# A selective scan in two passes per tile: g from TensorE into PSUM, exponentials in an SBUF ring, C and the softplus sums on GpSimd

## The edit

A tile goes in two passes of 32 units: the odd directions (1, 3), then the even ones (0, 2). For each image, pass and n, a table in DRAM holds eight 128 x 128 blocks with B on their diagonals; the tables are wiped with zeros in the stage before, and the diagonals are written in 4-byte elements in the first two tiles. TensorE multiplies the transposed dtu with a table and so writes g to PSUM. The exponentials go to a ring of eight SBUF tiles, where the scan's result replaces them. The sum over the two directions of a pass is taken from PSUM to `prod` by ScalarE, multiplied with C by GpSimd, and transposed back by TensorE: 32 products per tile instead of 16. The first pass's sum is turned to (h, w) order by ScalarE and added again. GpSimd forms the sums of the softplus.

```diff
-    PR = 12
+    PR = 8
+    TR = 4
+    DIRECTIONS = ((1, 3), (0, 2))
...
-        dA = [a.ps(f"dA{i}", [P, L]) for i in range(2)]
+        work = [a.ps(f"work{i}", [P, L]) for i in range(2)]
...
+            def make_g(q, h, n, c):
...
+                for m in range(BLOCKS):
+                    mm = pe.matmul(work[c][:, m * P:(m + 1) * P], dtu_t[:, DIRECTIONS[h][c], m * P:(m + 1) * P],
+                                   table[:, n % TR, m * P:(m + 1) * P], start=True, stop=True, skip_group_check=True)
+                mm.then_inc(g_made, 1)
+
+            def add_up(p, c):
+                flipped(states, ring[:, (2 * p + c) % RING], c == 0, c == 1).then_inc(h_used, 1)
...
+                        for p in range(NS):
+                            nxt = (q, h, p + 1) if p + 1 < NS else (q + 1, 1 - h, 0)
+                            lent = p in STEPS_AT or p in FLIP_AT
+                            pe.wait_ge(scanned, scanned_at(q, p, 0))
+                            make_g(*nxt, 0)
+
+                            pe.wait_ge(taken, taken_at(q, p - 1))
+                            if p in STEPS_AT:
...
+                                steps(DIRECTIONS[1 - h][c])
+                            if p in FLIP_AT:
...
+                                flip_dtu(c)
+                            if not lent:
+                                add_up(p, 0)
...
+                                for n in PRODUCTS_AT[p]:
+                                    add_product(q, n, n == 0 and h == 0)
+                            pe.wait_ge(scanned, scanned_at(q, p, 1))
+                            make_g(*nxt, 1)
...
+                            add_up(p, 1)
...
+            def take_sum(q, n):
+                act.wait_ge(h_used, used_at(q, n, 1))
+                act.wait_ge(p_done, added_at(q, n - PR))
+                act.activation(prod[:, n % PR], states[:], ACT.Identity).then_inc(taken, 1)
...
+            def times_c(q, n, c):
+                pool.wait_ge(taken, taken_at(q, n))
+                pool.tensor_tensor(blocks(prod[:, n % PR]), blocks(prod[:, n % PR]),
+                                   c.unsqueeze(2).to_broadcast([P, BLOCKS, P]),
+                                   ALU.mult).then_inc(times_done, 1)
...
+            def recur(q, p, c):
+                back = slice(L - 1, None, -1) if c else slice(0, L)
+                here, there = ring[:, (2 * p + c) % RING, back], work[c][:, back]
+                v.wait_ge(exp_ready, q * PU + (2 * p + c + 1 + 1))
+                v.wait_ge(g_made, q * PU + (2 * p + c + 1 + 1))
+                v.tensor_tensor_scan(here, here, there, 0.0, ALU.mult, ALU.add).then_inc(scanned, 1)
```

More of the change, by code:

```diff
@@ L314, in _, with scan @@
                                                        tapped if t < 8 else conv_done, 1)
-def scan(nc, sems, ident_in, w_dt, params, xc_dram, xdbl_dram, y_dram):
-    U = NK * NS
+def scan(nc, sems, ident_in, w_dt, params, xc_dram, xdbl_dram, tables, y_dram):
+    PU = 2 * NS
     RING = 8
-    HC = 2
-    PR = 12
+    AHEAD = RING // 2 - 1
+    PR = 8
+    TR = 4
     BLOCKS = L // P
[L336 to L351, removed]
+    DIRECTIONS = ((1, 3), (0, 2))
+    STEPS_AT = (1, 3)
+    DECAY_AT = (2, 4)
+    PLUS_AT = (3, 5)
+    CORRECT_AT = (4, 6)
+    LOG_AT = 7
+    COMBINE_AT = (8, 9)
+    DELTA_AT = (8, 10)
+    DTU_AT = (9, 11)
+    FLIP_AT = (10, 13)
+    Y_AT = 3
+    SKIP_AT = 4
+    A_AT = 8
+    DIAG_AT = 8
+    KEEP_AT = 13
+    PRODUCTS_AT = ((-3,), (-2,), (-1,), (), (), (0,), (1, 2), (3,), (4, 5), (6,), (7,), (8,), (9,), (10,), (11,), (12,))
+    USED = RING
+    ADDED = PR - 2
     def turned(ap):
@@ L406, in place, with scanned_at, used_at, taken_at @@
             return t % TILES // JT, t % JT
+        def scanned_at(q, p, c):
+            return q * PU + (2 * p + c + 1 + USED)
+        def used_at(q, p, c):
+            return q * PU + (2 * p + c + 1 + USED)
+        def taken_at(q, p):
+            return q * NS + (p + 3)
+        def times_at(q, p):
+            return q * NS + (p + 4)
+        def added_at(q, p):
+            return q * NS + (p + 4 + ADDED)
         @block.sync
@@ L421, in load_steps, with table_of, fill_diagonal, load_table @@
                 sp.dma_start(wdt[0:RK], w_dt[j]).then_inc(steps_loaded, 16)
[L423 to L428, removed]
+            def table_of(b, h, n):
+                return tables[(b * 2 + h) * NS + n]
+            def fill_diagonal(b, h, n):
+                whole = table_of(b, h, n).rearrange("p c -> (p c)")
+                row = xdbl_dram[RK + n, b, :]
+                there = [[L + 1, P], [P, BLOCKS]]
+                here = [[1, P], [P, BLOCKS]]
+                if h == 0:
+                    there = [[H * (L + 1), P // H], [L + 1, H], [P, BLOCKS]]
+                    here = [[1, P // H], [W, H], [P // H, BLOCKS]]
+                sp.dma_start(bass.AP(whole.tensor, whole.offset, there), bass.AP(row.tensor, row.offset, here),
+                             allow_slow_non_contiguous=True).then_inc(diagonals, 16)
+            def load_table(m):
+                b = place(m // PU)[0]
+                sp.dma_start(table[:, m % TR], table_of(b, m // NS % 2, m % NS)).then_inc(table_loaded[m % TR], 16)
+            FIRST = TR + 1
             sp.dma_start(ident[:], ident_in).then_inc(const_loaded, 16)
@@ L434, in _ @@
             for b in range(NB):
[L435 to L448, removed]
+                sp.dma_start(prod[0:NS, b], xdbl_dram[RK + NS:XR, b, :]).then_inc(const_loaded, 16)
@@ new lines, in _ @@
+            for m in range(FIRST):
+                fill_diagonal(0, m // NS, m % NS)
+            sp.sem_inc(y_stored, 16)
+            sp.wait_ge(diagonals, 16 * FIRST)
+            for m in range(TR):
+                load_table(m)
+            for q in range(2 * TILES):
+                t = q // 2
+                for p in range(NS):
+                    m = q * NS + p
+                    sp.wait_ge(g_made, q * PU + 2 * p + 2 + 1)
+                    if t == 0:
+                        sp.wait_ge(diagonals, 16 * min(m + FIRST, PU))
+                    elif t == JT - 1:
+                        sp.wait_ge(diagonals, 16 * NB * PU)
+                    if m + TR <= TILES * PU:
+                        load_table(m + TR)
+                    if t == 0 and m + FIRST < PU:
+                        fill_diagonal(0, (m + FIRST) // NS, (m + FIRST) % NS)
+                    if t == 1:
+                        fill_diagonal(1, m // NS % 2, m % NS)
+                    if q % 2 == 0 and p == 5:
+                        sp.wait_ge(y_evac, q + 1)
@@ L456, in _ @@
[L456 to L460, removed]
+                        sp.wait_ge(skipped, t + 1)
+                        sp.wait_ge(dtu_ready, 2 * q + 4)
+                        load_channels(t + 1)
+            sp.wait_ge(y_evac, 2 * TILES + 1)
             sp.dma_start(y_dram[TILES], yt[:]).then_inc(y_stored, 16)
@@ L480, in steps, with flip_dtu, add_product @@
             def steps(k):
[L481 to L500, removed]
+                halves(states, wdt[:, k, :], xd, True, True).then_inc(dts_ready, 1)
+            def flip_dtu(c):
+                flipped(states, dtu[:, c], True, True).then_inc(dtu_flipped, 1)
+            def make_g(q, h, n, c):
+                if n == 0:
+                    pe.wait_ge(dtu_turned, q * 2 + (c + 1))
+                if c == 0:
+                    pe.wait_ge(table_loaded[n % TR], q * (16 * NS // TR) + 16 * (n // TR + 1))
+                for m in range(BLOCKS):
[4 more added lines that the diff above has]
+                flipped(states, ring[:, (2 * p + c) % RING], c == 0, c == 1).then_inc(h_used, 1)
+            def add_product(q, n, first):
+                pe.wait_ge(times_done, times_at(q, n))
+                flipped(ysum, prod[:, n % PR], first, n % NS == NS - 1).then_inc(p_done, 1)
+            pe.sem_inc(g_made, 1)
             pe.sem_inc(h_used, USED)
@@ L504, in _ @@
             pe.sem_inc(skipped, 1)
[L505 to L508, removed]
+            pe.wait_ge(wiped, 4)
+            pe.wait_ge(const_loaded, 16 * (NB + 1))
+            pe.wait_ge(c_ready, NB)
+            for i, out in enumerate((work[0], work[1], states, ysum)):
                 for m in range(BLOCKS):
-                    mm = pe.transpose(dA[b][:, m * P:(m + 1) * P], prod[:, b, m * P:(m + 1) * P], ident[:])
+                    mm = pe.transpose(out[:, m * P:(m + 1) * P], prod[:, i, m * P:(m + 1) * P], ident[:])
             mm.then_inc(c_turned, 1)
+            pe.wait_ge(c_ready, 3 * NB)
+            flipped(ysum, prod[:, PR - 3], True, False)
             pe.wait_ge(steps_loaded, 32)
[L513 to L522, removed]
-                    add_term(i, k, 0)
-            pe.wait_ge(delta_ready, NK)
+            for c in range(2):
+                if c:
+                    pe.wait_ge(raw, c)
+                steps(DIRECTIONS[0][c])
+            for c in range(2):
+                pe.wait_ge(raw, 2)
+                if c:
```

(228 more changed lines are left out.)

275 lines of the change are left out of this document (74 added, 201 removed).

## The program it belongs to

```python
dts = jnp.einsum('bkrl,kdr->bkdl', x_dbl[:, :, :R], dt_projs_weight)
Bs = x_dbl[:, :, R:R + N]
Cs = x_dbl[:, :, R + N:]
delta = jax.nn.softplus(dts + dt_projs_bias[None, :, :, None])
A = -jnp.exp(A_logs).reshape(K, DI, N)
...
def step(h, inp):
    ut, dt, bt, ct = inp
    dA = jnp.exp(dt[..., None] * A)
    h = dA * h + (dt * ut)[..., None] * bt[:, :, None, :]
    y = jnp.sum(h * ct[:, :, None, :], axis=-1)
    return (h, y)
...
out_y = out_y + Ds.reshape(K, DI)[None, :, :, None] * xs
y = out_y[:, 0] + inv_y[:, 0] + wh_y + invwh_y
```

## Where the time went without the edit

| what | value |
|---|---|
| median of 3 runs (lowest to highest) | 7976.38 us (7973.68 to 7988.94) |
| profiled execution, its time | 7976.43 us |
| profiled execution, its span | 7974.6 us |
| granted TensorE clock, mean | 0.925 of full |
| TensorE matmul busy | 6539.4 us (82%) |
| VectorE busy | 5707.2 us (72%) |
| ScalarE busy | 4472.4 us (56%) |
| GpSimd busy | 4241.2 us (53%) |

### One profiled run, no edit

The page is one execution under the profiler, slowest core; times in us unless marked ns, Lnnn a source line. Parts: engine busy times, 40 slices in busy tenths (PEclk is TensorE's granted clock), DMA queues, the critical chain, the costliest instruction groups (busy, mean ns, idle before and its releaser), DMA issues. The chain is left out here.

```text
span 7974.6 us, 82976 instructions
## 1 busy us (share of the span) xinstructions
PE 6539.4 (82%) x27725; PEld 3974.6 (50%) x27762; DVE 5707.2 (72%) x4670; ACT 4472.4 (56%) x4663; POOL 4241.2 (53%) x1818
## 2 busy tenths in 40 slices
PE   8997777777777777777777777989778889799998
PEld 3434565555555555555655554434344434345554
DVE  5545999999999999999999996421399479303551
ACT  1116777777777777777777773201388345103550
POOL 0005999999989999998999993100000058100000
PEclk9998998889999898998989898999899989899999
DMA  2121111111111111111111113101311100122112
GB/s 85 61 74 42 56 59 56 58 59 59 57 56 59 56 57 60 60 56 56 61 53 61 58 56 135 63 21 42 42 32 30 44 4 0 41 71 67 46 41 75
DMA packets 192738, 432.98 MB, mean 54 GB/s; under 512 B 70635, under 2 KB 75243, under 8 KB 192188
## 3 DMA queue, kind: packets, MB, share of 16 engines
q1 hardware_dynamic: 192396, 428.64, 16.6%
HBM read 341.15 MB, written 87.43 MB: 54 GB/s over the span
## 5 line engine op out<-in xcount | busy, mean ns | idle before, releaser
L700 POOL TENSOR_TENSOR scan_g<-scan_b_row,scan_dtu 128x1024 f32<-128x1024 f32 x1536 | 3590.8, 2379 | 338.6 <-PE scan_states L475 325.3
L711 DVE TENSOR_TENSOR_SCAN scan_dA<-scan_dA,scan_g 128x1024 f32<-128x1024 f32 x768 | 1758.3, 2289 | 206.4 <-ACT scan_dA L636 203.6
L636 ACT ACTIVATE scan_dA<-scan_delta,scan_a_par 128x1024 f32<-128x1024 f32 x1536 | 1702.8, 1117 | 310.4 <-DVE scan_g L711 286.3
L711 DVE TENSOR_TENSOR_SCAN scan_g<-scan_dA,scan_g 128x1024 f32<-128x1024 f32 x768 | 1743.4, 2270 | 96.7 <-ACT scan_dA L636 96.7
L475 PE MATMUL scan_states<-scan_ident,scan_g 128*128 128x128 f32 x6144 | 974.2, 310 | 816.9 <-DVE scan_prod L717 805.8
L475 PEld LDWEIGHTS scan_states<-scan_ident,scan_g 128*128 128x128 f32 x6144 | 823.6, 162 | 1084.3 <-issue 1057.6
L475 PE MATMUL scan_states<-scan_ident,scan_back 128*128 128x128 f32 x6144 | 947.8, 305 | 168.4 <-ACT scan_back L597 164.8
L597 ACT ACTIVATE scan_back<-scan_dA 128x1024 f32<-128x1024 f32 x769 | 786.4, 1023 | 517.3 <-DVE scan_dA L711 514.7
L475 PEld LDWEIGHTS scan_states<-scan_ident,scan_back 128*128 128x128 f32 x6144 | 810.8, 158 | 407.4 <-ACT scan_back L597 298.8
L690 POOL TENSOR_TENSOR scan_dtu<-scan_delta,scan_xc 128x1024 f32<-128x1024 f32 x96 | 252.5, 2630 | 675.3 <-ACT scan_delta L594 670.6
L1500 DVE TENSOR_REDUCE att_top<-att_ps_s 128x1 f32<-128x1024 f32 x320 | 390.7, 1221 | 245.7 <-PE att_ps_s L1401 212.0
(11 more groups left out here) (196 smaller groups left out, 8469.3 us busy)
## 6 DMA issues: line engine op xcount, KB each, us to landing
scan_b_row<-xdbl_dram SPq DMA_DIRECT2D x384, 512.0 KB, 3.6
scan_xc<-xc_dram SPq DMA_DIRECT2D x25, 512.0 KB, 3.2
y_dram<-scan_yt SPq DMA_DIRECT2D x25, 512.0 KB, 5.5
z_dram<-pin_zt SPq DMA_DIRECT2D x24, 512.0 KB, 2.7
xc_dram<-pin_xc SPq DMA_DIRECT2D x24, 512.0 KB, 4.0
out_y<-y_dram SPq DMA_DIRECT2D x4, 3072.0 KB, 11.1
out_z<-z_dram SPq DMA_DIRECT2D x4, 3072.0 KB, 12.4
proj_o<-o SPq DMA_DIRECT2D x8, 1536.0 KB, 6.6
```

What stands on the lines that cost most here:

```text
L636: act.activation(dA[i % 2][:], delta[:, s, k], ACT.Exp, scale=a_par[:, s, k * NS + n:k * NS + n + 1]).then_inc(exp_ready, 1)
L700: pool.tensor_tensor(turned(unit) if k % 2 else plain(unit), plain(b_row[:, n % 2]), plain(dtu[:, k]), ALU.mult).then_inc(g_ready, 1)
L711: v.tensor_tensor_scan(x if k % 2 else y, x, y, 0.0, ALU.mult, ALU.add).then_inc(scanned, 1)
```

## Forecast, written ahead of the run

TensorE was to become the bound, 208 us per tile against 174: 7976 + 820 for TensorE's excess + 170 for waits, imperfect hiding and clock + 80 for diagonals and wiping = 9046, so 9050 us, range 8750 to 9600.

## Measured

Slower: a run takes 13.6% more time than it did.

| what | before | after |
|---|---|---|
| median of 4 runs (lowest to highest) | 7975.03 us (7971.42 to 7988.94) | 9065.75 us (9059.54 to 9067.75) |
| ratio, 95% interval | | 1.1363 (1.1343 to 1.1382) |
| span of the profiled execution | 7974.6 us | 9057.8 us |
| granted TensorE clock, mean over the span | 0.925 | 0.977 |

The account below looks back on a forecast made before the run.

Parts of the forecast that it names:

- VectorE as the bound before, TensorE after: In the scan's tiles, VectorE sets the pace before at about 174 us; TensorE becomes the bound after, 34 us per tile more.
- the prediction's 3,721 us of 3,920: Time that VectorE's scans and products were said to fill in the profiled stretch of the scan before the change.
- TensorE's 208 us per tile from rates of start to start: TensorE's work per tile: g 110 us, states 56, products 28, steps 7, flips 3.5, skip with carried half sum 3.4.
- 7 us per tile for waits, imperfect hiding and a clock below full: Allowance in each scan tile, including waits where the PSUM tile of states is lent for steps; 170 us in all.
- 80 us for diagonals and wiping: Scattering the diagonals with 4-byte elements in the first two tiles and wiping the tables adds some 80 us.
- ScalarE and GpSimd below the bound: Per scan tile, GpSimd needs 135 us (56 operations at about 2.4 us), ScalarE about 130 us, below or near VectorE's 146.
- The way to the other side: If a g costs only 0.87 us, like eight transposes, the kernel takes about 7500 us; chance of ending faster 0.04.
- TensorE's 153 us: TensorE's need per tile if a g costs 0.87 us, under the 174 us per tile of the kernel before.

## Looking back

### Why the prediction was right

The main cause is the g on TensorE. The kernel before took 174.2 us per tile and was paced by VectorE, as its trace reads, with about 146 us of scans and 19 us of products. The change took the products off VectorE, but gave TensorE 64 g per tile (the input term of the recurrence, made as a matmul with a diagonal), each of eight f32 matmuls of 128 columns, 1.78 us from start to start, 114 us in all. TensorE is then busy 97% of the scan, and a tile takes 220.1 us. With g made from the upper halves as bf16, 0.46 us each, the kernel took 8093 us instead of 9066 us. With half the positions left out of every scan it took 9067 us, no change, so VectorE and its loop are not the bound. With 96 of the 256 transposes of a tile's products left out it took 8834 us, and the 231.5 us saved are 92% of the time of those transposes (10.5 us per tile, 251 us).

The Trainium skill, FP8 and Floating Point Precision, section TensorE Precision Notes, says that true FP32 goes through the array in four passes; the trace agrees, with 1.78 us in f32 against 0.46 us in bf16, 3.9 times.

Point by point:

- VectorE as the bound before, TensorE after: right for the kernel after, by the three runs above. For the kernel before it is read from the trace alone, and the prediction's 3,721 us of 3,920 adds up groups whose records overlap: VectorE was busy 3664 us, with GpSimd close behind at 3604 us. VectorE's busy time after is 148.0 us per tile (3362 us in 5000, at 220.1 per tile), against 146 us forecast for the scans alone.
- TensorE's 208 us per tile from rates of start to start: nearly right. At the rates after it is 64 x 1.78 + 64 x 0.875 + 32 x 0.875 + 14 = 212 us. The g is 0.06 us longer than reckoned from matmuls of 512 columns, 4 us per tile, so its weight loads stay hidden but for that at most, as the sum assumed. Busy time alone would have misled: it counts the overlapping ends of short groups and the stretches at the lower clock, and the trace before shows about 156 ns per transpose by busy time, but 109 ns from start to start in a stretch at the full clock.
- 7 us per tile for waits, imperfect hiding and a clock below full: measured 220.1 - 212 = 8 us. Of these TensorE waits 2.0 us for ScalarE's reads of the steps and 1.9 us for its copies. About 3 us more come from the place where the loop over two tiles starts over, at which TensorE stands still for some 4 us and then runs at the lower clock; the prediction did not name it.
- 80 us for diagonals and wiping: wrong, and the one term that was clearly off. The first matmul of the steps starts 19 us later than before (621.5 against 602.4 us), which bounds what the wiping and the first diagonals cost. Even so the recurrence starts 23 us earlier than before: only two directions of the softplus come ahead of it and not four, and from those steps to the first scan it is 44 us and not 86 us. The tiles in which diagonals are written are no longer than the rest: the first two intervals between fillings of the store tile are 217.1 and 224.1 us, the next two 217.1 and 223.5 us. So outside the tiles the sum had 80 us more than before, and the kernel took some 20 us less. The error was hidden by the 4 us per tile of TensorE's work and the 1 us of waits that were missing, 24 x 5 = 120 us. That 9050 us came so close to 9066 us is partly luck: errors of about 100 us either way cancel.
- ScalarE and GpSimd below the bound: right, at 129.3 and 114.2 us per tile. GpSimd was put at 135 us; its operations with a broadcast operand took 1.90 us and not 2.4 us.
- The way to the other side, that a g at the cost of eight transposes would give about 7500 us: wrong. With a g of 0.46 us, below those 0.87 us, the kernel took 8093 us, 1.4% slower than before. The step that failed took the busiest engine's sum as the time; it even left out the 7 and 80 us of the prediction's own sum, with which TensorE's 153 us would have given about 7720 us. Four times per tile the one PSUM tile `states` is lent to the steps of the next pass, and four times to the flips; with these lendings shortened to 128 of 1024 positions besides, the kernel took 7668 us. Most of what then still lay above VectorE's 148 us per tile, 10.9 of 14 us, is by the trace one row per pass in which ScalarE makes two logarithms before it copies `states`, and TensorE waits 4 us for that copy.

### What to carry to other kernels

Before an elementwise product by a broadcast row is given to TensorE as a matmul with a diagonal, price it at the f32 rate: here 1.78 us per 128 x 1024 tile, against the 2.28 us of the scan that it feeds and twice in each row of two scans, so that with the transposes TensorE needs 6.2 us where the scans need 4.6 us. Take TensorE's price from one start to the next in a stretch without gaps, not from busy time or the length of a record. And when the bound is taken away on paper, look for the buffers that are lent between two uses: their waits cost 3.8 us per tile here while TensorE was the bound, and the shortened lendings were worth 17 us once it was not.

### What the runs showed of the hardware

- GpSimd's tensor_tensor on 128 x 1024 f32 takes 1.90 us where one operand is a broadcast column or block value, and 2.36 us with two full operands read in order (the product `dtu`, whose operand u is read in turned order for two of four directions, took 2.34 to 2.94 us). The groups of the kernel after, 900 to 5900 us:

```profile
L761 POOL TENSOR_TENSOR scan_t_u<-scan_t_l,scan_t_u 128x1024 f32<-128x1024 f32 x92 | 216.6, 2354 | 0.0
...
L758 POOL TENSOR_TENSOR scan_t_l<-scan_t_w,scan_one 128x1024 f32<-128x1024 f32 x92 | 174.1, 1893 | 7.2
```

- TensorE's granted clock in the scan was 0.90 before, when the engine was busy 77% of a stretch of 1000 us and idle between its groups, and 1.00 after (mean of 900 to 5900 us), when it was busy 97%. In the kernel before, TensorE was idle for 1.95 us, and the second group of eight transposes after that took 1.76 us to the next start, at a granted clock of 0.50; from 3008.35 us on a group took 0.87 us. The mean of 0.90 is a mixture of the two levels, 1.2 and 2.4 GHz. TensorE's rows, and the engines' view of the slow group:

```profile
3002.14 1.15 PE L475 MATMUL scan_states<-scan_ident,scan_g 128*128 128x128 f32 x8 [1.95 <-DVE scan_prod L717]
3003.32 1.97 PE L475 MATMUL scan_states<-scan_ident,scan_back 128*128 128x128 f32 x8
3005.08 1.71 PE L475 MATMUL scan_states<-scan_ident,scan_g 128*128 128x128 f32 x8
...
3003.30:3005.10 1.80, 1.78 (x9) 1.78 (x10) 1.56 (x2) 1.80 (x2) 1.80 (x2) 0.50 0.00 0
```

- bf16 operands that are read as every second 16-bit half of f32 words, weights and moving data alike, run at 0.46 us for eight matmuls of 128 columns, 57 ns each.
- The scan takes 2.287 us for 1024 positions and 1.221 us for 512, about 2.1 ns per position; VectorE's product of the kernel before took 1.21 us for 1024. The Trainium skill, DVE: opcode table, instruction layouts, handler registers and perf-mode slots, section 6 (Datapath and trigger behaviour), says that the scan runs at half throughput because each result is fed back; these numbers agree, with 1.9 times the time of the product.
